# Attention: the scores of two steps, then the weighing of two steps

### Which function is being tuned?

```python
qkv = jnp.einsum('bnc,cd->bnd', x, w_qkv)
qkv = qkv.reshape(b, n, 3, H, HD).transpose(2, 0, 3, 1, 4)
q, k, v = (qkv[0], qkv[1], qkv[2])
q = q * scale
attn = jnp.einsum('bhnd,bhmd->bhnm', q, k)
attn = jax.nn.softmax(attn, axis=-1)
out = jnp.einsum('bhnm,bhmd->bhnd', attn, v)
```

### What does the change do?

In the body of TensorE's attention loop the steps are taken two at a time. Four pairs of scores are issued, then both steps are weighed, then, where one is due, comes the turn, which now stands behind the weighing of steps 2 and 3 of a chunk where it stood behind that of step 1. The number of slots and the work of the other engines are as they were.

```diff
                 def body(it, first, last):
-                    for s in range(STEPS):
-                        for p in (2 * s + PAIRS_IN_FLIGHT, 2 * s + PAIRS_IN_FLIGHT + 1):
+                    for s in range(0, STEPS, 2):
+                        for p in range(2 * s + PAIRS_IN_FLIGHT, 2 * s + PAIRS_IN_FLIGHT + 4):
                             if not (last and p >= PAIRS):
                                 score_pair(it, p)
                         weigh(it, s)
-                        if s % NT == 1 and not (first and s < NT):
+                        weigh(it, s + 1)
+                        if s % NT == 2 and not (first and s < NT):
                             turn(it, s // NT - 1)
                     if last:
                         turn(it, OCH - 1)
```

### Where does the old version spend its time?

One profiled execution on the slowest core, in us unless ns is written; L12 is line 12 of the kernel. 1 busy time (PEld: TensorE's weight loads), 2 busy tenths in 40 slices (PEclk: granted clock), 3 DMA queues, 4 the chain that ended last, 5 costly groups with the idle time before them and its releaser, 6 DMA issues. The chain is left out here.

```text
span 1462.4 us, 25743 instructions
## 1 busy us (share of the span) xinstructions
PE 1323.8 (91%) x8674; PEld 490.3 (34%) x8674; DVE 510.3 (35%) x1603; ACT 1145.7 (78%) x1337; POOL 135.6 (9%) x176
## 2 busy tenths in 40 slices
PE   6728999999999999999999999999899999999997
PEld 3412222222222222222222222222266666666665
DVE  6950101010101010101000000000169999899998
ACT  5538999999999999999999999999834434343442
POOL 5440000000000000000000000000011212121210
PEclk8869999999999999999999999999999999999999
DMA  6964100010011000100010001000000101010100
GB/s 197 289 216 102 41 25 23 25 45 23 23 26 44 23 23 23 47 23 23 23 47 23 23 23 47 23 23 24 7 9 15 30 14 29 14 29 14 29 15 22
DMA packets 49923, 63.19 MB, mean 43 GB/s; under 512 B 5952, under 2 KB 25280, under 8 KB 49888
## 3 DMA queue, kind: packets, MB, share of 16 engines
q1 hardware_dynamic: 48736, 58.55, 14.3%
q10 hardware_dynamic: 1152, 4.19, 0.8%
HBM read 37.43 MB, written 25.17 MB: 43 GB/s over the span
## 5 line engine op out<-in xcount | busy, mean ns | idle before, releaser
L603 ACT ACTIVATE p_sb<-psum 128x1024 f32<-128x1024 f32 x1024 | 938.9, 1342 | 23.1 <-PE psum L552 23.1
L567 PE MATMUL psum<-p_sb,v_w 128*32 128x512 f32 x4096 | 546.3, 605 | 0.4 <-ACT p_sb L603 0.4
L552 PE MATMUL psum<-q_sb,k_sb 56*128 56x512 bf16 x2048 | 371.2, 386 | 55.4 <-ACT p_sb L603 12.3
L552 PEld LDWEIGHTS psum<-q_sb,k_sb 56*128 56x128 bf16 x2048 | 92.9, 93 | 556.7 <-ACT p_sb L603 543.4
L612 DVE COPY o_sb<-psum 128x512 f32<-128x512 f32 x64 | 44.3, 692 | 652.4 <-PE psum L567 652.4
L933 ACT ACTIVATE act_h<-psum 128x512 f32<-128x512 f32 x128 | 75.1, 597 | 139.2 <-PE psum L827 139.0
L1021 DVE SCALAR_TENSOR_TENSOR acc<-psum,comb,acc 128x128 f32<-128x128 f32 x512 | 143.9, 343 | 12.8 <-DVE acc L1021 3.0
L849 PEld LDWEIGHTS psum<-e,act_h 128*128 128x128 f32 x1024 | 130.6, 191 | 42.9 <-issue 40.6
L849 PE MATMUL psum<-e,act_h 128*128 128x128 f32 x1024 | 137.6, 278 | 0.2
L827 PE MATMUL psum<-x1T,e 128*128 128x512 f32 x256 | 130.2, 599 | 0.5 <-DVE silu L1042 0.5
L567 PEld LDWEIGHTS psum<-p_sb,v_w 128*32 128x32 f32 x4096 | 80.6, 108 | 132.9 <-issue 127.1
(11 more groups left out here) (90 smaller groups left out, 724.7 us busy)
## 6 DMA issues: line engine op xcount, KB each, us to landing
k_rows<-parts SPq DMA_DIRECT2D x48, 256.0 KB, 3.8
k_sb<-k_rows SPq DMA_DIRECT2D x64, 192.0 KB
q_sb<-q_rows SPq DMA_DIRECT2D x64, 128.0 KB
q_rows<-parts SPq DMA_DIRECT2D x24, 256.0 KB, 3.0
x_sb<-in_xT ACTq DMA_DIRECT2D x8, 512.0 KB, 5.1
q_sb<-q_rows SPq DMA_DIRECT2D x64, 64.0 KB
x_t<-in_x SPq DMA_DIRECT2D x16, 256.0 KB, 2.8
result<-o_t SPq DMA_DIRECT2D x16, 256.0 KB, 2.3
```

The source lines that it names most:

```text
L552: mm = pe.matmul(psum[:, 2 * slot(p) + hh], k_sb[rows, u, pair, t * P:(t + 1) * P], q_sb[rows, u, pair, c * NC:(c + 1) * NC], start=True, ...
L567: mm = pe.matmul(psum[32 * j:32 * j + 32, 6 + o % 2], v_w[:, u, t, j, :], p_sb[:, s % EXP_SLOTS, j, :], start=(t == 0), stop=(t == NT - 1))
L603: act.activation(p_sb[:, s % EXP_SLOTS, 2 * pair:2 * pair + 2, :], psum[:, 2 * slot(p):2 * slot(p) + 2, :], ACT.Exp).then_inc(exps, 1)
```

### How long did it take before?

| | |
|---|---|
| time, median of 3 | 1465.99 us (1465.6 to 1466.1) |
| span of the profiled execution | 1462.4 us |
| TensorE (PE) busy | 1323.8 us, 91% |
| ScalarE (ACT) busy | 1145.7 us, 78% |
| VectorE (DVE) busy | 510.3 us, 35% |
| exponentials, L603 | 1024, 938.9 us busy, idle before them 23.1 us |

### Faster or slower?

New time over old: 1.0308, so slower.

The changed kernel takes 1510.08 us (median of four runs, 1508.82 to 1512.4) against 1465.88 us for the kernel before in the same comparison: a ratio of 1.0308, 95% interval 1.0294 to 1.0323. It is 44 us slower, where 142 us were predicted: the direction was right and the size wrong.

A forecast was written before the change was run, and what follows sets the result against it. ScalarE's exponentials set the attention's pace; the change was to close a loop that ScalarE can't hide. 1466 us before + 105 loop + 38 turns = 1609 us, taken as 1608, range 1582 to 1632.

The forecast's parts named there:

- which instructions close the loop: TensorE's attention loop: fourth pair waits for the first pair's exponential, then two weighings, next block's first pair and its exponential; 4.07 us.
- the exponential at 1.35 us in the loop: Attention, ScalarE: each exponential lasts 1.35 us from start to release, counted whole in the loop of a double step.
- scores arrive some 0.4 us before their exponential is due: Attention before the change: scores issued behind the weighing last 0.39 us and still come some 0.4 us early.
- the two weighings, 1.95 us: Loop term on TensorE: one weighing at 1.00 us, the second perhaps a little cheaper, so 1.95 us together.
- The release: Loop term, counted twice: about 0.03 us after the exponential (estimated) and 0.03 us after the next pair's scores.
- The 105 us foreseen for the loop: Attention: loop of 4.07 us against ScalarE's 3.66 us, so 0.41 us for each of 256 double steps, 105 us.
- the turn in the open: Attention, TensorE: four transposes of 0.59 us, hidden in part before, fully exposed in the loop 64 times: 38 us.
- the 0.17 us ahead of the weight load behind a turn: Kernel before, behind the turn: the score pair waits a further 0.17 us, so the turn is hidden in part.
- The prediction's strongest way to the other side: Attention: 0.23 us issue gap saved, second weighing costs half, loop closes within 3.66 us; about 1455 us; chance of faster 0.02.

### Why the direction was right and the size wrong

**The main cause.** In the changed order TensorE issues four pairs of scores and then weighs the values with the exponentials of two steps, a double step. This puts TensorE and ScalarE in a closed loop that is as long as ScalarE's own work (3.68 us for 3.67), so the turn, four transposes that take 0.59 us together, in one double step of four, has no room left and stands in the open: 63 x 0.59 = 37 us of loss. Moving the turn ahead of the fourth pair of scores, with the two weighings still in a row, brought the time from 1510.1 to 1475.0 us, 35 of the 44 us lost. With the transposes done twice, 0.44 us more in each turn, the changed kernel lost a further 28.8 us (63 turns x 0.44 = 27.7) and the kernel before only 11.8 us.

**Right: which instructions close the loop.** The prediction said that the fourth pair of a block waits for an exponential to end, that both weighings come behind it, and that the next block's scores and exponential wait for them. The trace shows just this chain, and neither engine full all the time: in 700 us of the attention ScalarE idles 24.2 us, TensorE waits 112.1 us for exponentials.

**Wrong: the exponential at 1.35 us in the loop.** This is the term that failed. The prediction took 1.35 us, the recorded mean from start to end in the kernel before, for the time that an exponential takes once its scores are there. That mean holds queueing. The prediction itself reckoned that scores arrive some 0.4 us before their exponential is due, and yet put the whole 1.35 us into the loop, where they don't wait. In an unbroken row of the kernel before, the recorded starts are 0.904 us apart and the ends 0.917, so the recorded duration grows by 13 ns from one exponential to the next, from 1.27 us behind a turn to 1.45 us ahead of the next one. In the loop every fourth exponential waits for its scores and no queue builds up. The recorded durations are another set, min, median and max in ns of the kernel before and then of the changed kernel, 300 to 1000 us:

```profile
L603 ACT ACTIVATE p_sb<-psum x765: 1272/1347/1447, 299.1 to 999.4; 128x1024 f32<-128x1024 f32 x192
```

```profile
L604 ACT ACTIVATE p_sb<-psum x730: 1018/1028/1045, 299.1 to 999.9; 128x1024 f32<-128x1024 f32 x183
```

Where it starts on an idle engine it takes 1.02 us, 0.33 us less than the term. With the four transposes done twice in the order of before, 0.18 us more were expected behind each turn from this reading of the durations (0.44 less 1.276 - 1.02 = 0.26), and the trace had 0.19. The second term that was too large is the two weighings, 1.95 us for a measured 1.85: the second in a row costs 0.86 us where a single one between scores cost 1.00. The release, the time from the end of one engine's instruction to the start of the other's that waited for it, estimated at 0.03 us with no row behind it, is 0.05 us, twice. So the loop is 1.02 + 0.05 + 0.32 + 1.85 + 0.39 + 0.05 = 3.68 us for the 4.07 predicted, and ScalarE needs 4 x 0.917 = 3.67 us in any case. The 105 us foreseen for the loop are 5 us: by the ends of the exponentials each double step is 0.02 us longer than ScalarE's pace. That the loop came out just as long as ScalarE's work is a coincidence of these terms; the direction didn't hang on it, as the turn alone makes the kernel slower.

By the Trainium skill ("ScalarE: Activation LUTs", What ACT_TABLE_LOAD costs) an activation with immediate scale and bias takes 186 ns and 0.833 ns for each element of a row, and two in a row overlap by about 93 ns. An estimate from that page is 186 + 0.833 x 1024 = 1039 ns, and 946 ns in a row; the trace has 1018 to 1045 and 917, so it roughly agrees.

**Right: the turn in the open.** It was priced at 0.59 us x 64 = 38 us. The trace shows a double step of 4.28 us with a turn and of 3.68 us without, and the last turn lies behind the loop: 63 x 0.59 = 37 us. One reading beside it was wrong and changed no term: the 0.17 us ahead of the weight load behind a turn is no further wait for ScalarE. It lies within the 0.59 us, and it is 0.17 us in the changed kernel too, where the exponential named as releaser had ended about 1 us earlier. In the old order the turn was hidden whole, with some 0.26 us to spare.

**The sum as measured.** The stretch of exponentials grew by 47 us in the profiled execution: 37 us of turns, 5 us of double steps a hair longer than ScalarE's pace (0.02 us, 255 times), 3 us at the heads of iterations (0.22 us, 15 times, read from the ends of successive exponentials), where the last pair of an iteration takes another slot and the wait moves to an earlier pair, and about 2 us in the very first block. Both of its weighings ran while the clock was granted at 0.50; the second row is the next block:

```profile
121.17:124.74 3.57, 3.57 (x18) 0.59 (x17) 0.00 (x0) 2.16 (x3) 0.00 (x0) 0.50 1.20 297
126.75:128.60 1.85, 1.85 (x18) 0.42 (x16) 0.00 (x0) 1.85 (x3) 0.00 (x0) 1.00 0.02 3
```

Two weighings took 3.57 us there and 1.85 us in the next block, and ScalarE idled 2.02 us before its eighth exponential; in the order of before it idled 0.36 us in its first block, before its sixth.

**What was not the cause.** The later place of the turn: moved two steps later in the old order, it left the time at 1463.4 us, a ratio of 0.9995 (0.9985 to 1.0004). The prediction's strongest way to the other side, that the weighings put together save the gap between kinds of matmul and the time falls to 1455 us, had a true part: the second weighing is 0.14 us cheaper (0.86 for 1.00, and not half), and without that the loop would be 3.82 us and not at ScalarE's pace. It gives no gain, since ScalarE, with 0.917 us for each exponential, was the limit before.

**What stays open.** With the turn ahead of the fourth pair 11 us were left against the kernel before (1475.0 for 1464.1). The stretch of exponentials accounts for 10 of them in the trace, 949.4 us for 939.2: the heads of the iterations, the first block and 0.02 us in each double step. No run removed these. With four steps at a time, eight pairs of scores and then four weighings, the kernel took 1950.1 us in one run where 1721 were expected; TensorE's granted clock fell to a mean of 0.81 there, and that run's time doesn't test the loop.

### What carries over to other kernels?

When one engine feeds a saturated one through a few slots, follow the loop from the release of a slot to the next work that it feeds, and compare that length with the saturated engine's time for the same work. The difference is the room (none in the changed order, 3.68 us against 3.67), and any odd piece of work inside the loop costs its full length once the room is gone; put it where the feeding engine waits anyway. In that sum, price the saturated engine's instruction at its duration on an idle engine: a recorded duration above that holds time in a queue (1.27 to 1.45 us here for 1.02), and where the input was the last thing to come, behind a turn, the surplus was the room.

### What did the runs show of the hardware?

- The recorded duration of one and the same activation (128 x 1024, PSUM to SBUF) was 1.02 us on an idle ScalarE and up to 1.45 us with work queued ahead of it, at the same 0.917 us from end to end. In an unbroken row it grew by 13 ns from one to the next, with starts 0.904 us apart and ends 0.917, so the surplus over 1.02 us is no direct measure of how early the input was. Behind a turn it fell back, and there it told the room: 0.26 us were read from it behind a turn (1.276 less 1.02), and 0.44 us of added transposes lost 0.19 us there.
- With eight pairs of scores and then four weighings in a row the granted clock fell to 0.50 (1.2 GHz) again and again, 126 times in 128 blocks, and the kernel took 1950 us. Before it fell TensorE had issued its pairs one by one, with waits of 0.53 us between them; it rose within the weighings. In the changed order, whose double step holds one such wait of 0.55 us, the granted clock was 1.00 from 300 to 1000 us.
- A weighing (4 x 2 matmuls of 512 columns in fp32, four side by side) took 1.00 us alone between scores and 0.86 us behind another weighing.
